# The sort's comparison row moved from SBUF to PSUM in a two-layer graph network

### What is the reference?

```python
edge_index = jnp.stack([src, dst])
h = relu(layernorm(x)); x = x + L0(h, edge_index)   # 8-head attention, segment sums
h = relu(layernorm(x)); x = x + L1(h, edge_index)   # cosine attention, segment max and sums
```

### Which lines change?

The row 0 to 127 is copied once to PSUM, and `to_part` reads it from there. The values and the order of all other instructions stay.

```diff
         qkv_ps = [PS[:, 2560 + 512 * k:2560 + 512 * k + 3 * D] for k in range(QT)]
+        part_ps = PS[:, 3584:3584 + P]
...
             nc.vector.tensor_copy(tri_b[:, :], tri[:, :]).then_inc(s_prep, 1)
+            link(nc.vector.tensor_copy(part_ps, iota[:, :]))
             ts(rest_b[:, :], tri[:, :], -1.0, 1.0, ALU.mult, ALU.add).then_inc(s_prep, 1)
...
                     tt(to_part[:, k, :, :], over(pos_r[:, r, col:col + BATCH], P),
-                       under(iota[:, :], BATCH), ALU.is_equal).then_inc(s_topart, 1)
+                       under(part_ps, BATCH), ALU.is_equal).then_inc(s_topart, 1)
```

### Where does the old version spend its time?

The page is one execution under the profiler, slowest core; times in us unless marked ns, Lnnn a source line. Parts: engine busy times, 40 slices in busy tenths (PEclk is TensorE's granted clock), DMA queues, the critical chain, the costliest instruction groups (busy, mean ns, idle before and its releaser), DMA issues. The chain is left out here.

```text
span 5803.2 us, 108642 instructions
## 1 busy us (share of the span) xinstructions
PE 4561.4 (79%) x25285; PEld 3881.1 (67%) x25286; DVE 4015.7 (69%) x11566; ACT 2225.5 (38%) x8407; POOL 4155.4 (72%) x4084
## 2 busy tenths in 40 slices
PE   5888766777777777777777349889888899998887
PEld 2777664666666666665666248788777788887776
DVE  8998856666676666666666666666666666666664
ACT  4988850000000000000000255555555555555553
POOL 0788876777777777777777347777777777777773
PEclk7988866666666666666666557887778877787876
DMA  1000003333333333333334522222222222222236
GB/s 43 15 18 18 18 5 93 101 102 102 102 102 102 102 102 102 101 101 102 102 102 98 47 54 53 53 53 53 53 53 52 54 53 52 53 53 53 53 52 49
DMA packets 192407, 388.50 MB, mean 67 GB/s; under 512 B 78488, under 2 KB 102562, under 8 KB 192166
## 3 DMA queue, kind: packets, MB, share of 16 engines
q0 software_dynamic: 159168, 361.59, 26.3%
q1 hardware_dynamic: 31162, 20.67, 1.3%
q10 hardware_dynamic: 1836, 4.03, 0.3%
HBM read 367.60 MB, written 15.20 MB: 66 GB/s over the span
## 5 line engine op out<-in xcount | busy, mean ns | idle before, releaser
L837 POOL DMA_INDIRECT h_rows<-h_table,idx_ring x1824 | 1760.1, 965 | 725.0 <-issue 536.4
L837 POOL DMA_INDIRECT kv_rows<-kv_table,idx_ring x1824 | 1796.3, 985 | 556.2 <-issue 554.7
L975 PE MATMUL psum<-q_sb,hotT 128*128 x3648 | 784.8, 383 | 430.3 <-DVE prod L1012 429.2
L975 PEld LDWEIGHTS psum<-q_sb,hotT 128*128 128x128 f32 x3648 | 678.5, 278 | 538.8 <-issue 537.9
L954 ACT ACTIVATE vx<-clip 128x32 f32<-128x32 f32 x456 | 104.5, 229 | 2237.0 <-DVE clip L1036 2237.0
L989 PE MATMUL psum<-vx,hot 128*128 128x136 f32 x3648 | 837.7, 399 | 152.4 <-DVE acc L1043 150.6
L989 PEld LDWEIGHTS psum<-vx,hot 128*128 128x128 f32 x3648 | 722.9, 286 | 316.5 <-issue 243.2
L393 POOL DMA_INDIRECT sorted_edges<-stage,addr x414 | 588.2, 1421 | 274.6 <-ACT stage L543 148.7
L1012 DVE TENSOR_TENSOR prod<-psum,kv_rows 128x512 f32<-128x512 f32 x456 | 315.0, 691 | 624.6 <-DMA kv_rows<-kv_table,idx_ring 624.0
L1405 DVE SCALAR_TENSOR_TENSOR prod<-psum,h_rows 128x128 f32<-128x128 f32 x1824 | 529.2, 346 | 255.3 <-DMA h_rows<-h_table,idx_ring 239.2
L1363 PE MATMUL psum<-h_rows,hotw 128*128 128x129 f32 x3648 | 664.1, 338 | 0.0
(11 more groups left out here) (204 smaller groups left out, 6030.6 us busy)
## 6 DMA issues: line engine op xcount, KB each, us to landing
kv_rows<-kv_table,idx_ring POOLq DMA_INDIRECT x1824
h_rows<-h_table,idx_ring POOLq DMA_INDIRECT x1824
sorted_edges<-stage,addr POOLq DMA_INDIRECT x414
kv_table<-kv SPq DMA_DIRECT2D x21, 256.0 KB, 2.1
rows<-loc_rows SPq DMA_DIRECT2D x228, 4.0 KB
out<-q_sb SPq DMA_DIRECT2D x2, 1536.0 KB
h_sb<-h_now SPq DMA_DIRECT2D x21, 128.0 KB, 2.0
h_table<-acc SPq DMA_DIRECT2D x1, 1820.0 KB, 11.2
```

What stands on the lines that cost most here:

```text
L837: pool.indirect_dma_start(out=G[:, u, j, :], out_offset=None, in_=table, in_offset=bass.IndirectOffsetOnAxis(ap=idx[:, u, j:j + 1], axis=0 ...
L975: last = nc.tensor.matmul(Q_ps[k][:, j * P:(j + 1) * P], hotT[:, k, j * P:(j + 1) * P], q_sb[:, ds(blk, 1), :].rearrange("p o f -> p (o f) ...
```

### What were the times without the change?

| what | value |
|---|---|
| time, median of 3 runs | 5812.48 us (5808.86 to 5823.16) |
| the profiled execution's own time | 5804.92 us |
| its span | 5803.2 us |
| placement of the sort: first `to_part` / last `to_part` start | 113.7 / 823.5 us |
| last scatter: start, length | 879.13 us, 0.96 us |
| first gather of the edge layer | 897.90 us |
| VectorE busy, 200 to 300 us | 97.13 us of 100 |
| VectorE busy, 400 to 500 us | 87.29 us of 100 |
| TensorE, ScalarE, GpSimd busy, 400 to 500 us | 78.58, 82.55, 82.62 us of 100 |
| granted TensorE clock, 400 to 500 us | 0.88 of full speed |

### What did the forecast say?

VectorE and GpSimd were taken to share the bound of the sort's placement, in series with the gathers. About 48 us less VectorE wait plus a shorter final scatter queue made about 60 us: 5752 us, range 5730 to 5790 us.

### What happened to the run time?

Faster: a run takes 1.1% less time than it did.

The kernel takes 5748.30 us (median of 7 runs, 5745.09 to 5763.90) against 5813.63 us (8 runs): a ratio of 0.989, 95% interval 0.9878 to 0.9901, so 65 us less.

The account below looks back on a forecast made before the run.

Parts of the forecast that it names:

- GpSimd's scatters fill nearly the whole stage: Sort's placement, about 114 to 880 us: 414 scatters at 1.72 us each, 712 us, nearly the whole stage.
- VectorE share the bound: Sort's placement: VectorE, with 162 `to_part` at 1484 ns, bounds it jointly with GpSimd, yet loses 55.9 us before `addr`.
- the changed operation hardly changes: `to_part` in the sort's placement: 1.49 us expected with one input in PSUM, against 1484 ns before.
- a PSUM row read at half rate: Rival on `to_part`: it takes 2.8 us and the kernel about 5960 us; chance of a slower kernel 0.07.
- at most 139 us of the scatters' time goes: Scatters under `to_part` in the sort: 162 x 0.86 us saved at most, leaving GpSimd needing about 570 to 600 us.
- 48 of the 55.9 us go: VectorE's wait before `addr` for scatters of the chunk two back: about 48 of 55.9 us disappears.
- TensorE and ScalarE, over 80% busy, take some back: Sort's placement: these two engines keep the saving on VectorE's 55.9 us wait down to about 48 us.
- 46 scatters run from about 760 to 818 us: End of the sort's placement: the leftover scatters, at 1.26 us each, end at 818 instead of 880 us.
- The forecast of 60 us: Whole kernel: the shorter wait before `addr` and shorter queue of leftover scatters together save about 60 us.

### Why was the prediction right?

**The main cause.** While VectorE ran `to_part` with both inputs in SBUF, a scatter that GpSimd began under it stood still until `to_part` ended: all 143 scatters begun under a `to_part` took 1.09 us or more, and with the row in PSUM all 134 of them took 0.97 us or less. GpSimd's 414 scatters, one after another with only 0.30 us between them, set the length of the sort's placement. With the row in PSUM the scatters' mean fell from 1421 to 1052 ns, the placement ended 66 us earlier, and the kernel went from 5813.63 to 5748.30 us. That it is the pair of SBUF inputs was shown from both sides: with the row in another SBUF tile the kernel took as long as before (5792.41 against 5793.40 us, ratio 1.0), and with the other input moved to PSUM and the row left in SBUF it gained as much (5729.82 against 5793.40 us, a ratio of 0.9899; the change's own is 0.989).

**That GpSimd's scatters fill nearly the whole stage: right.** The prediction added up 414 x (1.42 + 0.30) = 712 us, which is all of the time from the first scatter to the last (165.9 to 880.09 us). It had VectorE share the bound, on account of its busy time and its wait; but once the scatters had begun GpSimd never waited for VectorE, and it was VectorE that waited. With the PSUM row in only three of nine batches the scatters' busy time fell by 36 us and their end moved by 37 us, against the kernel with the row in an SBUF tile of its own.

**That the changed operation hardly changes: right, with a weak working.** The forecast of 1.49 us was another operation with one input in PSUM (691 ns for 512 elements) and 1.04 ns for each of 768 more; it compares with 1479 ns. But 1484 ns over 1280 elements is 1.16 ns, and about 1.03 ns comes out only if the 691 ns are taken off first, which assumes that PSUM costs nothing. The rival, a PSUM row read at half rate (2.8 us, 5960 us in all), did not occur.

**That at most 139 us of the scatters' time goes: too low, and not because of `to_part`.** 152.7 us went. The 139 us were 0.86 us for each of the 162 `to_part`, and the 0.86 us came from one scatter. An estimate from the timelines puts each held scatter's stretch, from 0.13 us after its start to 0.83 us before its end, down to the VectorE operation with two SBUF inputs that ran then. By it `to_part` had held the scatters up for about 130 us, 0.80 us apiece, and all of that went. The other 22 us came from operations that were not changed, under which the scatters now fall at other moments: the one-hot comparison (`acc` in the rows) held them for 6 us in place of 24, the product `to_place` (`ends` in the rows) for 11 in place of 19, `is_place` for 22 in place of 19. With the PSUM row in three of nine batches the same estimate gives `to_part` 91 us, 39 us less than 130. The low figure did no harm, since VectorE became the limit well before that: GpSimd's pauses between its scatters grew from 125.9 to 209.9 us and took up most of the difference.

**That 48 of the 55.9 us go in which VectorE waited, ahead of `addr`, for scatters of the chunk two back, since TensorE and ScalarE, over 80% busy, take some back: too low.** (From 400 to 500 us TensorE was in fact busy for 78.58 us of 100.) The last `to_part` started 58.0 us earlier: of VectorE's idle time 54.8 us went ahead of `addr` and 5.4 us ahead of `is_place`. TensorE and ScalarE took nothing back: VectorE is busy for 98.7 and 98.95 us in the two stretches shown (before, 87.29 and 89.26). ScalarE rose to 91.41 and 92.51 us and still kept up.

**That at the end 46 scatters run from about 760 to 818 us: right.** They ran from 756.07 to 813.84 us; before, the scatters ended at 880.09 us. The prediction doesn't say what its 760 us rests on. Measured from the start of the last `to_part`, the scatters left over took 48.3 us instead of 56.6 us, 8 us less; with the 58.0 us that makes the 66 us by which the sort's placement ended earlier.

The forecast of 60 us came out at 65 us: the mechanism was right, and the mis-sized term is the share of VectorE's wait, put at 48 us where the last `to_part` came 58.0 us earlier.

### What carries over to other kernels?

Where an indirect DMA that GpSimd issues takes a different time at different moments, lay its rows beside VectorE's in the timeline: if the long ones end a fixed time after one kind of VectorE operation, that operation is likely to hold them up, and in this kernel moving either one of its two SBUF inputs to PSUM was enough. Here it paid because GpSimd was the limit of the stage, and only until VectorE was full: 152.7 us less of scatter time became 66 us. The time of the changed operation itself, 1484 and 1479 ns, showed nothing of it.

### What did the runs show of the hardware?

In the kernel before, 149 of the 414 scatters end 0.81 to 0.85 us after a `to_part`; in the kernel after none does. Undisturbed a scatter takes 0.96 us, so nearly all of a held one comes after the hold. `is_place`, which still has both inputs in SBUF, holds scatters in the same way; two rows of the kernel after show it (the two end at 442.31 and 443.14 us, 0.83 us apart):

```profile
441.67 0.64 DVE L754 TENSOR_TENSOR is_place<-place_b,place_no 128x920 bf16<-128x920 bf16 x1
441.73 1.41 POOL L394 DMA_INDIRECT sorted_edges<-stage,addr  x1 [0.30 <-issue]
```

The distance is not the same behind every operation: 16 scatters of the kernel after that are held by `ends` alone (the product `to_place`, two SBUF inputs, 1858 ns) end 0.69 to 0.72 us after it.

An operation with two SBUF inputs that starts when a scatter is already running costs neither of them time: in the kernel before, a `to_part` that began at 405.92 us took 1.50 us, and the scatter that had begun at 405.16 us took 0.96 us. So it is for 66 `to_part` of that kernel, begun 0.61 to 0.94 us into a scatter that nothing had held (1.45 to 1.54 us, the scatters at most 1 us), and for 88 `is_place` of the kernel after, begun 0.02 to 0.89 us into one (0.61 to 0.71 us, the scatters at most 1.01 us). The Trainium skill (page "SBUF — State Buffer", section "SBUF: two separate sides") says that whichever of the two starts first keeps the shared ports for its whole instruction, with two-input operations contending only with a GpSimd operation that reads SBUF. Of that, the hold by VectorE agrees here, and a hold of `to_part` or `is_place` by a running scatter is not seen.

A running scatter does hold an operation with one SBUF input and constants. In the kernel after, `row_i` met one and ended at 441.40 us, with the scatter (441.42 us):

```profile
440.46 0.96 POOL L394 DMA_INDIRECT sorted_edges<-stage,addr  x1 [0.30 <-issue]
...
441.04 0.36 DVE L739 TENSOR_SCALAR row_i<-row_i 128x23 int32<-128x23 int32 x1
```

That row took 0.33 to 0.36 us in 14 of its 18 runs, each ending with a scatter, and 0.18 us in the other four. Its mean rose from 178 to 313 ns, 2.4 us over 18 of them, and that of the `row_i` behind it from 171 to 258 ns. That was not followed up.
